# Cross-attention and feed-forward on one core: the second batch's norm turned ahead of the first step, its keys fetched earlier

## The chip, the cores and the metric

The kernel runs on one core of one Trainium2 chip, in one launch. The host only lays data out. The metric is the device time of the launch in microseconds; a median of three runs is given for the kernel before.

## The reference

Four batches of 256 tokens with 512 features go through one block: layer norm, cross-attention to 64 context tokens (32 heads of 16, 8 key heads), residual, layer norm, a gated feed-forward of width 1792, residual. Everything is float32.

```python
def reference(x, ctx, mask, w1, w1_scale, w3, w3_scale, w2, w2_scale):
    x = x + xattn(layernorm(x), ctx, ctx, mask)       # softmax(q k / 4 + mask) v
    xf = layernorm(x).reshape(-1, 512)
    g = linear(xf, w1, w1_scale)                      # weights times a scale per 128x128 block
    u = linear(xf, w3, w3_scale)
    return x + linear(silu(g) * u, w2, w2_scale).reshape(x.shape)
```

`linear` also quantises its input by blocks and multiplies the scale back at once, which leaves the input as it was up to rounding.

## The kernel before

The program is written out by hand for each engine; nothing is reordered, and semaphores alone tie the engines together. Every feed-forward product is split for accuracy: weights and inputs are each kept as a rounded high half and the remainder, the low half, and three matmuls (high by high, low by high, high by low) replace one.

**Steps and slots.** The width of 1792 is cut into 14 chunks of 128, so 4 batches give 56 steps (`STEPS`). A step on TensorE does `g` (12 matmuls of 128x256, lines 491 to 493), then `u` (12), then the output product of two steps earlier (12, lines 509 to 511, `LAG` = 2). Each step has three thirds, called slots; slot s lies in step s // 3. Between the thirds TensorE does a piece of the next batch's attention and norm, at slots fixed in tables: `SCORE`, `SHIFT`, `VALUE` for one group of 128 features of the attention, `NORM_AT` for a norm. A norm has a turn (transposes of `x` into PSUM, line 330), statistics on DVE (line 580), a power of minus one half with a Newton step on POOL (`root_of` in the prologue, `roots_of` later, lines 886 to 910), the normalisation on DVE into `x_tok` (line 602) and the transposes back (line 339). For batch 1 the first norm's turn is at slot 0 and the way back at slot 4.

**Prologue.** Ahead of step 0 batch 0 is done alone: norm, scores in two halves of 128 tokens, exponents on ScalarE (line 775), weighing on DVE (lines 617 to 628), second norm. TensorE fills some waits with matmuls that nobody reads (`warm`, line 318).

**Weights.** A chunk has three pieces (kinds 0, 1, 2 for w1, w3, w2). A piece of 128x512 is loaded by SP into one of two raw buffers per kind, scaled by ScalarE in four instructions (line 801), rounded into `w_hi`, and the remainder goes into `w_lo` on POOL (line 933). SP may load chunk k only when the low half of chunk k - 2 is done (line 279). The first 12 pieces (`EARLY`), chunks 0 to 3, belong to the prologue, and POOL rounds them (line 940) as well; the other 30 of the first pass lie in slots given by `piece_slots`, where ScalarE scales a piece in its slot and rounds kind 0, DVE rounds kinds 1 and 2 a slot later (line 691), and POOL subtracts two slots after ScalarE's. Nine chunks stay on the core (`RING`).

**Order on the queues.** SP issues loads in program order, the keys and values of batch 1 behind the weights of chunks 2 and 3 (lines 302 to 307). POOL does pieces 0 to 7, batch 0's second powers, pieces 8 to 11, the two residual additions `half_add`, and then the steps, in which batch 1's first `roots_of` is at slot 1. ScalarE's prologue has the maxima rows, the exponents and the scalings interleaved (lines 856 to 871). DVE does `gate` (line 665, after ScalarE's tanh, line 832) in a step's second third and `hidden` (line 673) in its last; the maxima of the scores (line 630) follow the gate.

Of the kernel before, what the change touches and what calls it, by code (L numbers as in the profile page):

```python
# [7 lines left out]
F32 = mybir.dt.float32  # L8
# [53 lines left out]

EARLY = 12
LATER = CHUNKS - RING


def piece_slots():
    at = {}
    for m in range(EARLY, 3 * CHUNKS):
        at.setdefault((m - EARLY) * (SLOTS - 4) // (3 * CHUNKS - EARLY), []).append(divmod(m, 3))  # L70
    for k in range(CHUNKS, len(LOADS)):
        p, j = 1 + (k - CHUNKS) // LATER, (k - CHUNKS) % LATER
        for kind in range(3):
            at.setdefault(SLOTS * p + 3 * (3 + 2 * j) + 2 * kind, []).append((k, kind))
    return at
# [6 lines left out]
def nt(b, which, j):  # L82
# [11 lines left out]
VALUE = {at + 5: q for q, at in OCTET_AT.items()}  # L94
NORM_AT = {(1, 0): (0, 4), (1, 1): (32, 37), (2, 0): (34, 40), (2, 1): (SLOTS + 30, SLOTS + 35),
           (3, 0): (SLOTS + 32, SLOTS + 38), (3, 1): (2 * SLOTS + 30, 2 * SLOTS + 35)}
TURN = {turn: norm for norm, (turn, back) in NORM_AT.items()}
BACK = {back: norm for norm, (turn, back) in NORM_AT.items()}

# [5 lines left out]
def build(nc, xq, xr, kd, vd, mask, sel, scales, w1, w3, w2, out):  # L105
    with ExitStack() as ctx:
# [133 lines left out]

        def t_bank(b, which, j):
            if (b, which) == (0, 0):
                return f_ps[:, 2 + j, :]
            return s_ps[:, 2 + j, :] if which == 0 or b == 0 else s_ps[:, j, :]

        def tokens(b, j):
# [10 lines left out]
        def _(sp):  # L257
# [37 lines left out]
            load_values(0)  # L295
            load_x(1)

            for k in range(2, len(LOADS)):
                load_weights(k)
                if k in (5, 9):  # L300
                    load_x((k + 3) // 4)
                if k in (2, 6, 10):
                    load_keys((k + 2) // 4, range(0, 2))
                if k in (3, 7, 11):
                    load_keys((k + 1) // 4, range(2, 4))
                if k in (3, 8, 12):
                    load_values((k + 1) // 4 if k == 3 else k // 4)
                if k >= CHUNKS and (k - CHUNKS) % LATER == RAW - 1:
                    store((k - CHUNKS) // LATER)
# [4 lines left out]
        def _(pe):  # L314
# [5 lines left out]
            def turn(b, which, j):  # L320

                if which == 0:
                    pe.wait_ge(in_x[2 * b + j], 16)
                    if b >= 2:
                        pe.wait_ge(a_done, OCTS * b)
                else:
                    pe.wait_ge(r_done, OCTS * (b + 1))
                dst = t_bank(b, which, j)
# [148 lines left out]
            def hidden_half(n, kind):  # L477
# [5 lines left out]
                if n == 0:  # L483
                    pe.wait_ge(a_done, OCTS)
                pe.wait_ge(w_hi_done[kind], k + 1)
                pe.wait_ge(w_lo_done[kind], k + 1)
# [9 lines left out]
            def output_step(n):  # L496
                b, k = n // CHUNKS, LOAD_OF[n]
                ring = LOADS[k][1]
                if n % CHUNKS == 0 and n > 0:
                    pe.wait_ge(y_taken, 2 * b)  # L500
                pe.wait_ge(w_hi_done[2], k + 1)
                pe.wait_ge(w_lo_done[2], k + 1)
# [51 lines left out]
            for j in range(2):  # L554
                sum_turn_attention(j)
            warm(8)
            back(0, 1, 0)
            back(0, 1, 1)
            warm(5)
            for n in range(STEPS):  # L560
# [5 lines left out]
        def _(dve):  # L566
# [10 lines left out]
            def statistics(b, which, j):  # L577
                k = nt(b, which, j)
                dve.wait_ge(x_turned, k + 1)
                link(dve.bn_stats(stat6[:, k, :], t_bank(b, which, j)))  # L580
# [15 lines left out]
            def normalise(b, which, j):  # L596
                k = nt(b, which, j)
                dve.wait_ge(ln_stat, k + 1)
                dve.wait_ge(ln_rstd, k + 1)
                if k >= 2:  # L600
                    dve.wait_ge(x_back, k - 1)
                dve.tensor_scalar(x_tok[:, k % 2, :], t_bank(b, which, j), mv[:, k, 0:1], rstd[:, k:k + 1],
                                  ALU.subtract, ALU.mult).then_inc(ln_norm, 1)
# [79 lines left out]
            def round_weights(k, kind):  # L683
                c, slot, free = LOADS[k]
                dve.wait_ge(wd_done[kind], OCTS * (k + 1))
                if 3 * (k - 1) + kind < EARLY:

                    dve.wait_ge(w_lo_done[kind], k)
                if free is not None:
# [52 lines left out]
            low_half(0, 0)  # L742
            low_half(0, 1)
            for n in range(STEPS):
                step(n)
# [3 lines left out]
        def _(act):  # L749
# [53 lines left out]
            def round_weights(k, kind):  # L803
                c, slot, free = LOADS[k]
                act.wait_ge(wd_done[kind], OCTS * (k + 1))
                if 3 * (k - 1) + kind < EARLY:

                    act.wait_ge(w_lo_done[kind], k)
                if free is not None:
# [48 lines left out]
            maximum_rows(0)  # L858
            early(2)
            maximum_rows(1)  # L860
# [3 lines left out]
            half_exponent(0, 1)  # L864
            early(3, 4)
            half_exponent(1, 0)
            half_exponent(1, 1)
            early(5, 6, 7, 8, 9, 10)
            high_half(0, 0)
            high_half(0, 1)  # L870
            early(11)
            for n in range(STEPS):
# [5 lines left out]
        def _(pool):  # L878
# [51 lines left out]
            def low(k, kind):  # L930
                slot = LOADS[k][1]
                pool.wait_ge(w_hi_done[kind], k + 1)
                pool.tensor_tensor(w_lo[:, slot, kind, :, :], w_raw[:, kind, k % RAW, :, :], w_hi[:, slot, kind, :, :].bitcast(F32),  # L933
                                   ALU.subtract).then_inc(w_lo_done[kind], 1)

            def early(m):

                k, kind = divmod(m, 3)
                pool.wait_ge(wd_done[kind], OCTS * (k + 1))
                pool.tensor_copy(w_hi[:, LOADS[k][1], kind, :, :], w_raw[:, kind, k % RAW, :, :]).then_inc(w_hi_done[kind], 1)  # L940
                low(k, kind)

            def attention(slot):
                if slot - 1 in TURN:
                    roots_of(*TURN[slot - 1])
# [110 lines left out]
```

## Time and profile before

| | |
|---|---|
| median of three runs | 336.33 us (336.32 to 336.46) |
| profiled execution, whole time | 336.5 us |
| its span on the core | 334.7 us |
| TensorE busy | 320.5 us, 96% of the span |
| weight loads of TensorE | 294.6 us, 88% |
| DVE, ScalarE, POOL busy | 178.5, 191.8, 185.8 us |
| mean granted clock of TensorE | 0.989 of full speed |
| moved by DMA | 29.15 MB, 87 GB/s |

The profile is of one execution, so its times are set against its own 336.5 us, of which 1.8 us lie around the span. In a timeline a row gives the start in microseconds, the length, the engine, the line, the operation with its tiles, how often it occurs in a row, and in brackets how long the engine sat idle before it and on what it waited. Ends of matmuls are modelled and rows of neighbours can overlap a little.

### The profile page before, as it was taken

The page shows a single profiled execution, that of the slowest core. Times are in us where ns is not written, and L with a number is a line of the kernel's source. Part 1 is how long each engine was busy: PE and PEld are TensorE (multiplying, and loading weights), DVE is VectorE, ACT ScalarE, POOL GpSimd, SP SyncE. Part 2 cuts the span into 40 slices and gives each one's busy share as a digit, 9 for nine tenths or more (in the row PEclk, how much of TensorE's full clock was granted, in tenths as well). Part 3 has the DMA queues.
Part 4 walks back from the last instruction along what each step waited for, and adds up shares of the span by engine and source line. Part 5 has one row for each costly group of instructions (what it writes and reads, how often), then busy time and mean ns, then how long its engine had stood idle before and what let it go on. Part 6 is the DMA issues. An engine that isn't in the chain of part 4 may idle for free.

```text
span 334.7 us, 7599 instructions
## 1 busy us (share of the span) xinstructions
PE 320.5 (96%) x2857; PEld 294.6 (88%) x2858; DVE 178.5 (53%) x393; ACT 191.8 (57%) x535; POOL 185.8 (56%) x231
## 2 busy tenths in 40 slices
PE   6889769999999999999999999999999999999995
PEld 3666659899899999988999999988999999999995
DVE  2727456668567836647747546647735423333332
ACT  2479657967877423576556513676556415666630
POOL 3559995867577920355565810364557513666550
PEclk9999797999999999999999999999999999999999
DMA  6744445546524311112122311122222403233001
GB/s 150 247 113 110 135 137 149 147 122 168 141 72 128 95 63 63 33 37 90 65 64 66 94 33 65 31 49 79 66 68 75 112 0 89 70 96 95 1 2 64
DMA packets 30676, 29.15 MB, mean 87 GB/s; under 512 B 12976, under 2 KB 19504, under 8 KB 30640
## 3 DMA queue, kind: packets, MB, share of 16 engines
q1 hardware_dynamic: 29136, 28.34, 29.8%
q10 hardware_dynamic: 1504, 0.33, 0.5%
q8 instruction: 23, 0.38, 0.5%
q14 instruction: 13, 0.11, 0.1%
HBM read 26.56 MB, written 2.10 MB: 86 GB/s over the span
## 4 chain that ended last, share of the span: by engine, by line
PE 82%; DVE 6%; ACT 4%; POOL 3%; issue 3%; DMA 1%; SPq 0%; DVEq 0%; POOLq 0%
PE f_ps L491 16%; PE f_ps L492 15%; PE f_ps L493 15%; PE f_ps L509 8%; PE f_ps L510 7%; PE f_ps L511 7%; PE s_ps L458 2%; PE s_ps L437 2%; PE s_ps L446 2%; ACT w_raw L801 2%; PE s_ps L461 2%; PE s_ps L330 2%; PE s_ps L339 2%; DMA xs<-xr_dram 1%; POOL w_lo L933 1%
## 5 line engine op out<-in xcount | busy, mean ns | idle before, releaser
L933 POOL TENSOR_TENSOR w_lo<-w_raw,w_hi 128x512 fp32r<-128x512 f32 x87 | 111.6, 1289 | 34.8 <-DVE w_hi L691 33.3
L491 PE MATMUL f_ps<-xn_hi,w_hi 128*128 128x256 f32 x448 | 129.8, 290 | 0.7 <-DVE tg L665 0.4
L493 PE MATMUL f_ps<-xn_lo,w_hi 128*128 128x256 f32 x448 | 127.4, 284 | 0.0
L492 PE MATMUL f_ps<-xn_hi,w_lo 128*128 128x256 f32 x448 | 127.2, 284 | 0.0
L801 ACT ACTIVATE w_raw<-w_raw,scl 128x128 f32<-128x128 f32 x348 | 107.9, 391 | 0.0
L491 PEld LDWEIGHTS f_ps<-xn_hi,w_hi 128*128 128x128 f32 x448 | 85.7, 191 | 8.6 <-issue 8.6
L492 PEld LDWEIGHTS f_ps<-xn_hi,w_lo 128*128 128x128 f32 x448 | 85.3, 190 | 0.0
L493 PEld LDWEIGHTS f_ps<-xn_lo,w_hi 128*128 128x128 f32 x448 | 84.9, 190 | 0.0
L953 POOL TENSOR_TENSOR h_lo<-h,h_hi 128x256 fp32r<-128x256 f32 x56 | 41.3, 737 | 71.5 <-ACT h_hi L841 69.2
L665 DVE SCALAR_TENSOR_TENSOR tg<-th,f_ps 128x256 f32<-128x256 f32 x56 | 23.5, 420 | 76.0 <-ACT th L832 75.9
L509 PE MATMUL f_ps<-h_hi,w_hi 128*128 128x256 f32 x224 | 64.0, 286 | 0.0
L510 PE MATMUL f_ps<-h_lo,w_hi 128*128 128x256 f32 x224 | 63.2, 282 | 0.0
L511 PE MATMUL f_ps<-h_hi,w_lo 128*128 128x256 f32 x224 | 63.2, 282 | 0.0
L832 ACT ACTIVATE th<-f_ps 128x256 f32<-128x256 f32 x56 | 21.3, 381 | 63.5 <-PE f_ps L493 63.3
L509 PEld LDWEIGHTS f_ps<-h_hi,w_hi 128*128 128x128 f32 x224 | 42.6, 190 | 2.1 <-issue 2.1
L511 PEld LDWEIGHTS f_ps<-h_hi,w_lo 128*128 128x128 f32 x224 | 42.7, 191 | 0.0
L510 PEld LDWEIGHTS f_ps<-h_lo,w_hi 128*128 128x128 f32 x224 | 42.7, 190 | 0.0
L841 ACT ACTIVATE h_hi<-h 128x256 fp32r<-128x256 f32 x55 | 22.6, 410 | 26.2 <-DVE h L673 26.2
L691 DVE TENSOR_REDUCE w_hi<-w_raw 128x512 fp32r<-128x512 f32 x50 | 34.0, 680 | 3.1 <-ACT w_raw L801 2.9
L673 DVE TENSOR_TENSOR h<-tg,f_ps 128x256 f32<-128x256 f32 x56 | 23.5, 420 | 21.7 <-PE f_ps L493 21.3
L633 DVE TRANSPOSE_TENSOR_REDUCE max<-s_ps 128x32 f32<-128x1024 f32 x12 | 15.0, 1251 | 7.0 <-PE s_ps L437 7.0
L768 ACT ACTIVATE e<-s_ps 128x1024 f32<-128x1024 f32 x12 | 12.3, 1026 | 7.5 <-PE s_ps L446 7.4
(129 smaller groups left out, 302.7 us busy)
## 6 DMA issues: line engine op xcount, KB each, us to landing
w_raw<-w_dram SPq DMA_DIRECT2D x87, 256.0 KB, 2.7
xs<-xr_dram SPq DMA_DIRECT2D x8, 256.0 KB, 4.1
out_dram<-xs SPq DMA_DIRECT2D x8, 256.0 KB, 2.3
kt<-kd_dram SPq DMA_DIRECT2D x28, 32.0 KB, 2.6
vp<-vd_dram SPq DMA_DIRECT2D x16, 16.0 KB, 2.4
e<-mask_dram ACTq DMA_DIRECT2D x1, 128.0 KB, 2.6
kt<-kd_dram ACTq DMA_DIRECT2D x4, 32.0 KB, 2.9
scl<-scales_dram SPq DMA_DIRECT2D x1, 84.0 KB, 2.7
```

The costliest lines, as they stand in the source:

```text
L491: pe.matmul(dst, w_hi[:, ring, kind, o, :], xn_hi[:, b % 2, o, :], start=(o == 0), stop=False)
L492: pe.matmul(dst, w_lo[:, ring, kind, o, :], xn_hi[:, b % 2, o, :], start=False, stop=False)
L493: last = pe.matmul(dst, w_hi[:, ring, kind, o, :], xn_lo[:, b % 2, o, :], start=False, stop=(o == OCTS - 1))
L509: pe.matmul(y, w_hi[:, ring, 2, o, :], hi, start=fresh, stop=False, skip_group_check=True)
L510: pe.matmul(y, w_hi[:, ring, 2, o, :], lo, start=False, stop=False, skip_group_check=True)
L511: last = pe.matmul(y, w_lo[:, ring, 2, o, :], hi, start=False, stop=(n % CHUNKS == CHUNKS - 1), skip_group_check=True)
L665: dve.scalar_tensor_tensor(out=tg[:, :], in0=th[:, :], scalar=1.0, in1=g_ps[:, 0:S], op0=ALU.add, op1=ALU.mult).then_inc(tg_done, 1)
L673: dve.tensor_tensor(h[:, n % 2, :], tg[:, :], u_ps[:, 0:S], ALU.mult).then_inc(h_done, 1)
L691: dve.tensor_reduce(w_hi[:, slot, kind, :, :], w_raw[:, kind, k % RAW, :, :].unsqueeze(3), AX.X, ALU.max).then_inc(w_hi_done[kind], 1)
L801: act.activation(raw[:, o, :], raw[:, o, :], ACT.Copy, scale=scl[:, LOADS[k][0], kind, o:o + 1]).then_inc(wd_done[kind], 1)
L933: pool.tensor_tensor(w_lo[:, slot, kind, :, :], w_raw[:, kind, k % RAW, :, :], w_hi[:, slot, kind, :, :].bitcast(F32), ALU.subtract).then_ ...
L953: pool.tensor_tensor(h_lo[:, n % H_BUFS, :], h[:, n % 2, :], h_hi[:, n % H_BUFS, :].bitcast(F32), ALU.subtract).then_inc(h_lo_done, 1)
```

## The change

Five things are rearranged; what is computed stays the same.

1. TensorE turns batch 1 for its first norm in the prologue, into two PSUM banks that the output product uses later, and DVE takes the statistics right behind batch 0's second norm. Eight and five warm-up matmuls become six and four. The way back stays at slot 4.
2. SP issues batch 1's keys and values ahead of the weights of chunk 2.
3. POOL does batch 0's second powers after seven pieces instead of eight, batch 1's powers ahead of pieces 10 and 11, and the two residual additions in slots 5 and 6.
4. POOL scales the piece (1, 1) itself, and ScalarE's scalings stand in another order around the maxima and the exponents.
5. The other 30 pieces lie in slots 4 to 36 instead of 0 to 36. `w_hi_done` no longer counts the first four chunks, for which POOL's own low half tells that both are done, and the waits that kept its counts in order go.

```diff
-        at.setdefault((m - EARLY) * (SLOTS - 4) // (3 * CHUNKS - EARLY), []).append(divmod(m, 3))
+        at.setdefault(4 + (m - EARLY) * (SLOTS - 8) // (3 * CHUNKS - EARLY), []).append(divmod(m, 3))
...
-NORM_AT = {(1, 0): (0, 4), (1, 1): (32, 37), (2, 0): (34, 40), (2, 1): (SLOTS + 30, SLOTS + 35),
+NORM_AT = {(1, 0): (None, 4), (1, 1): (32, 37), (2, 0): (34, 40), (2, 1): (SLOTS + 30, SLOTS + 35),
...
+            if (b, which) == (1, 0) and turned:
+                return f_ps[:, j, :]
...
             load_x(1)
+            load_keys(1, range(4))
+            load_values(1)
             for k in range(2, len(LOADS)):
                 load_weights(k)
...
-                if k in (2, 6, 10):
+                if k in (6, 10):
                     load_keys((k + 2) // 4, range(0, 2))
...
-                pe.wait_ge(w_hi_done[kind], k + 1)
+                if k >= AHEAD:
+                    pe.wait_ge(w_hi_done[kind], k + 1 - AHEAD)
...
-            warm(8)
+            for j in range(2):
+                turn(1, 0, j)
+            warm(6)
             back(0, 1, 0)
             back(0, 1, 1)
-            warm(5)
+            warm(4)
...
-                dve.wait_ge(wd_done[kind], OCTS * (k + 1))
-                if 3 * (k - 1) + kind < EARLY:
-                    dve.wait_ge(w_lo_done[kind], k)
+                dve.wait_ge(wd_done[kind], scaled(k, kind))
...
             low_half(0, 1)
+            statistics(1, 0, 0)
+            statistics(1, 0, 1)
...
-            early(2)
+            early(2, 3)
             maximum_rows(1)
...
             half_exponent(0, 1)
-            early(3, 4)
             half_exponent(1, 0)
             half_exponent(1, 1)
-            early(5, 6, 7, 8, 9, 10)
+            early(5, 6, 7, 8, 9)
             high_half(0, 0)
             high_half(0, 1)
-            early(11)
+            early(10, 11)
...
+                if (k, kind) == SCALED_BY_POOL:
+                    pool.wait_ge(in_w[kind][k % RAW], 16 * (k // RAW + 1))
+                    link(pool.tensor_tensor(raw, raw, scl[:, LOADS[k][0], kind, :].unsqueeze(2).broadcast_to([P, OCTS, P]), ALU.mult))
...
             def attention(slot):
+                if slot in (5, 6):
+                    half_add(slot - 5)
...
-            for m in range(8):
+            for m in range(7):
                 early(m)
             root_of(2)
             root_of(3)
-            for m in range(8, EARLY):
+            for m in range(7, 10):
                 early(m)
-            half_add(0)
-            half_add(1)
+            roots_of(1, 0)
+            for m in range(10, EARLY):
+                early(m)
```

## Rows read from the trace of the kernel before

**Rows 1.** The page: granted clock of TensorE in 40 slices, in tenths.
```profile
PEclk9999797999999999999999999999999999999999
```

**Rows 2.** Table of stretches: engines' busy us, then granted clock, DMA share, GB/s.
```profile
38.00:39.00 1.00, 1.00 (x5) 0.82 (x4) 0.11 (x1) 1.00 (x4) 1.00 (x2) 0.50 0.79 197
51.00:52.00 1.00, 1.00 (x7) 1.00 (x6) 0.24 (x1) 1.00 (x5) 1.00 (x2) 0.50 0.43 162
120.00:334.70 214.70, 210.96 (x1818) 200.81 (x1816) 106.30 (x240) 110.70 (x305) 98.76 (x114) 1.00 0.20 59
```

**Rows 3.** Timeline of TensorE (start, us, what, idle before), then two chain rows.
```profile
25.20 0.64 PE L401 MATMUL s_ps<-e,vp 128*32 128x128 f32 x16 [1.07 <-ACT e L775]
...
35.38 1.37 PE L339 MATMUL s_ps<-ident,x_tok 128*128 128x128 f32 x8 [2.53 <-DVE x_tok L602]
...
48.55 1.38 PE L339 MATMUL s_ps<-ident,x_tok 128*128 128x128 f32 x8 [2.53 <-DVE x_tok L602]
50.28 0.36 PE L491 MATMUL f_ps<-xn_hi,w_hi 128*128 128x256 f32 x1 [0.35 <-DVE tg L665]
...
38.58 0.21 PE f_ps L491
...
54.54 0.32 PE f_ps L491
```

**Rows 4.** Timeline of POOL, 15 to 56 us.
```profile
23.14 0.61 POOL L940 CAST w_hi<-w_raw 128x512 fp32r<-128x512 f32 x1 [3.26 <-ACT w_raw L801]
...
27.29 0.61 POOL L940 CAST w_hi<-w_raw 128x512 fp32r<-128x512 f32 x1 [0.27 <-ACT w_raw L801]
...
33.03 0.57 POOL L892 TENSOR_TENSOR root<-ve,nhalf 128x1 f32<-128x1 f32 x1
...
34.93 0.19 POOL L898 TENSOR_TENSOR rstd<-root,newton 128x1 f32<-128x1 f32 x1
...
42.75 2.55 POOL L928 TENSOR_TENSOR xs<-xs,att 128x512 f32<-128x512 f32 x2
45.38 0.24 POOL L905 TENSOR_SCALAR ve<-mv 128x2 f32<-128x2 f32 x1
```

**Rows 5.** Timeline of DVE, 10 to 58 us.
```profile
32.11 0.15 DVE L585 TENSOR_SCALAR ve<-mv 128x1 f32<-128x1 f32 x1
...
34.51 1.53 DVE L602 TENSOR_SCALAR x_tok<-s_ps,mv,rstd 128x512 f32<-128x512 f32 x2
...
47.69 1.53 DVE L602 TENSOR_SCALAR x_tok<-s_ps,mv,rstd 128x512 f32<-128x512 f32 x2 [3.43 <-issue]
...
54.62 1.25 DVE L633 TRANSPOSE_TENSOR_REDUCE max<-s_ps 128x32 f32<-128x1024 f32 x1 [0.69 <-PE s_ps L437]
...
57.45 0.42 DVE L647 TENSOR_REDUCE max_rows<-rows 128x256 fp32r<-128x256 f32 x1
```

**Rows 6.** Timeline of ScalarE, 10 to 58 us.
```profile
49.25 1.32 ACT L755 ACTIVATE xn<-s_ps 128x512 f32<-128x512 f32 x2 [3.23 <-PE s_ps L339]
50.46 2.44 ACT L801 ACTIVATE w_raw<-w_raw,scl 128x128 f32<-128x128 f32 x8
```

**Rows 7.** SP's timeline; keys' tile (ns min, median, max); weights' time to landing.
```profile
11.43 1.27 SPq L261 DMA_DIRECT2D xs<-xr_dram  x2
...
L267 SPq DMA_DIRECT2D kt<-kd_dram x12: 567/608/1448, 2.6 to 31.6; - x12
...
DMA to landing us min/median/max: 2.4/2.9/5.2
```

**Rows 8.** Timelines of POOL and then TensorE, 100 to 122 us.
```profile
105.22 0.22 POOL L905 TENSOR_SCALAR ve<-mv 128x2 f32<-128x2 f32 x1 [1.72 <-DVE mv L582]
...
112.86 1.30 POOL L933 TENSOR_TENSOR w_lo<-w_raw,w_hi 128x512 fp32r<-128x512 f32 x1
...
114.26 0.36 PE L491 MATMUL f_ps<-xn_hi,w_hi 128*128 128x256 f32 x1
...
116.20 0.36 PE L491 MATMUL f_ps<-xn_hi,w_hi 128*128 128x256 f32 x1 [0.27 <-issue]
```

More of the change, by code:

```diff
@@ L63 @@
 EARLY = 12
+AHEAD = EARLY // 3
+SCALED_BY_POOL = (1, 1)
 LATER = CHUNKS - RING
@@ L94 @@
 VALUE = {at + 5: q for q, at in OCTET_AT.items()}
-NORM_AT = {(1, 0): (0, 4), (1, 1): (32, 37), (2, 0): (34, 40), (2, 1): (SLOTS + 30, SLOTS + 35),
+NORM_AT = {(1, 0): (None, 4), (1, 1): (32, 37), (2, 0): (34, 40), (2, 1): (SLOTS + 30, SLOTS + 35),
            (3, 0): (SLOTS + 32, SLOTS + 38), (3, 1): (2 * SLOTS + 30, 2 * SLOTS + 35)}
-TURN = {turn: norm for norm, (turn, back) in NORM_AT.items()}
+TURN = {turn: norm for norm, (turn, back) in NORM_AT.items() if turn is not None}
 BACK = {back: norm for norm, (turn, back) in NORM_AT.items()}
@@ L239, in half_out, with t_bank, scaled @@
             return [s_ps[:, 2 - 2 * j + k, :] for k in range(2)]
-        def t_bank(b, which, j):
+        def t_bank(b, which, j, turned=False):
             if (b, which) == (0, 0):
                 return f_ps[:, 2 + j, :]
+            if (b, which) == (1, 0) and turned:
+                return f_ps[:, j, :]
             return s_ps[:, 2 + j, :] if which == 0 or b == 0 else s_ps[:, j, :]
+        def scaled(k, kind):
+            return OCTS * (k + 1 - (kind == SCALED_BY_POOL[1] and k >= SCALED_BY_POOL[0]))
         def tokens(b, j):
@@ L301, in _ @@
                     load_x((k + 3) // 4)
-                if k in (2, 6, 10):
+                if k in (6, 10):
                     load_keys((k + 2) // 4, range(0, 2))
-                if k in (3, 7, 11):
+                if k in (7, 11):
                     load_keys((k + 1) // 4, range(2, 4))
-                if k in (3, 8, 12):
-                    load_values((k + 1) // 4 if k == 3 else k // 4)
+                if k in (8, 12):
+                    load_values(k // 4)
                 if k >= CHUNKS and (k - CHUNKS) % LATER == RAW - 1:
@@ L327, in turn @@
                     pe.wait_ge(r_done, OCTS * (b + 1))
-                dst = t_bank(b, which, j)
+                dst = t_bank(b, which, j, True)
                 for o in range(OCTS):
@@ L500, in output_step @@
                     pe.wait_ge(y_taken, 2 * b)
-                pe.wait_ge(w_hi_done[2], k + 1)
+                if k >= AHEAD:
+                    pe.wait_ge(w_hi_done[2], k + 1 - AHEAD)
                 pe.wait_ge(w_lo_done[2], k + 1)
@@ L579, in statistics @@
                 dve.wait_ge(x_turned, k + 1)
-                link(dve.bn_stats(stat6[:, k, :], t_bank(b, which, j)))
+                link(dve.bn_stats(stat6[:, k, :], t_bank(b, which, j, True)))
                 if b > 0:
@@ L601, in normalise @@
                     dve.wait_ge(x_back, k - 1)
-                dve.tensor_scalar(x_tok[:, k % 2, :], t_bank(b, which, j), mv[:, k, 0:1], rstd[:, k:k + 1],
+                dve.tensor_scalar(x_tok[:, k % 2, :], t_bank(b, which, j, True), mv[:, k, 0:1], rstd[:, k:k + 1],
                                   ALU.subtract, ALU.mult).then_inc(ln_norm, 1)
@@ L804, in round_weights @@
                 c, slot, free = LOADS[k]
-                act.wait_ge(wd_done[kind], OCTS * (k + 1))
-                if 3 * (k - 1) + kind < EARLY:
-                    act.wait_ge(w_lo_done[kind], k)
+                act.wait_ge(wd_done[kind], scaled(k, kind))
                 if free is not None:
@@ L931, in low @@
                 slot = LOADS[k][1]
-                pool.wait_ge(w_hi_done[kind], k + 1)
+                pool.wait_ge(w_hi_done[kind], k + 1 - AHEAD)
                 pool.tensor_tensor(w_lo[:, slot, kind, :, :], w_raw[:, kind, k % RAW, :, :], w_hi[:, slot, kind, :, :].bitcast(F32),
@@ L938, in early @@
                 k, kind = divmod(m, 3)
-                pool.wait_ge(wd_done[kind], OCTS * (k + 1))
-                pool.tensor_copy(w_hi[:, LOADS[k][1], kind, :, :], w_raw[:, kind, k % RAW, :, :]).then_inc(w_hi_done[kind], 1)
-                low(k, kind)
+                raw = w_raw[:, kind, k % RAW, :, :]
+                if (k, kind) == SCALED_BY_POOL:
+                    pool.wait_ge(in_w[kind][k % RAW], 16 * (k // RAW + 1))
+                    link(pool.tensor_tensor(raw, raw, scl[:, LOADS[k][0], kind, :].unsqueeze(2).broadcast_to([P, OCTS, P]), ALU.mult))
+                else:
+                    pool.wait_ge(wd_done[kind], scaled(k, kind))
+                hi = w_hi[:, LOADS[k][1], kind, :, :]
+                link(pool.tensor_copy(hi, raw))
+                pool.tensor_tensor(w_lo[:, LOADS[k][1], kind, :, :], raw, hi.bitcast(F32),
+                                   ALU.subtract).then_inc(w_lo_done[kind], 1)
             def attention(slot):
+                if slot in (5, 6):
+                    half_add(slot - 5)
                 if slot - 1 in TURN:
```

## The prediction

> **What bounds the kernel now.** I read four views, in this order. The table of stretches says which engine is the limit: from 120 us to the end TensorE is busy 210.96 of 214.70 us at full clock, and what is missing is the tail after the last matmul [rows 2]. So nothing can be won there except by removing matmuls, and the change removes none. The row of granted clock over the span has two dips, in the fifth and the seventh slice [rows 1]; the table of stretches shows them as 0.50 at 38 to 39 and at 51 to 52 us [rows 2], which is 1.2 GHz instead of 2.4. TensorE's timeline tells what came ahead of each: 2.53 us without work before the transposes of line 339 at 35.38, and again 2.53 us at 48.55; an idle of 1.07 us at 25.20 was followed by no fall [rows 1, 3]. Both waits end on `x_tok`, the normalised tokens, and the timelines of POOL and DVE say who was late. At 33.03 POOL takes the power for batch 0's second norm, although its input was ready at 32.26 and the first half of it a microsecond sooner; it was in the weights' rounding [rows 4, 5]. At 45.38 it begins batch 1's norm, behind two additions that start at 42.75, and `x_tok` follows at 47.69 [rows 4, 5]. So the prologue and the first two steps are bound by POOL's order, everything after by TensorE.
>
> **The sum, as milestones of TensorE.** I walk the new program order up to `u` of step 2, which starts at 54.54 now [rows 3], and then look for what is late next. A slot is a third of a step; twelve matmuls of a half step take 1.44 us at full clock (0.12 each).
>
> 1. Weights of the prologue. POOL idles 3.26 us before its fourth piece, waiting for ScalarE's scaling [rows 4]. ScalarE now scales that piece before its second row of maxima, so the fourth piece starts at 19.9 instead of 23.14. The fifth piece, (1, 1), POOL now scales itself. The trace has no POOL product with a broadcast operand: its nearest rows are the addition over 128x512, two in 2.55 us, and the 0.24 us for a tiny one [rows 4]; I take 1.3 us, with 0.25 and 2.6 as ends. A piece's copy and subtraction take 1.91 (from one piece's start to the next), so (1, 1) is done at 25.1, between 24.1 and 26.4. The sixth piece waited for ScalarE until 27.29 [rows 4]; ScalarE has one piece fewer to scale, so not later than that. Seven pieces are then done by 31.1 at the latest, by 29.4 if ScalarE is early. That hides the price of the product at either end.
>
> 2. Batch 0's second norm. Two of its exponents now run before two scalings, so TensorE's 1.07 us idle at 25.20 moves behind them, but the weighing on DVE, which it then waits for, ends when it did: about 0.15 us won. The variances are ready at 31.05 and 32.1 (32.26 now, [rows 5]). POOL starts the second power at 32.15 at the soonest, and needs from there to the end of `rstd` 1.55 us (33.03 to 35.12 for both powers and the rest, less 0.54 for the first, [rows 4]): 33.7. `x_tok` of the second half runs 33.85 to 34.6 instead of to 36.04 [rows 5]: 1.45 us sooner. Transposes, ScalarE's high half and DVE's low half follow as now, so that the low half ends at 36.7; of the five warm-up matmuls, which ran at half clock to 38.58 and ended last, four are left and are over by 36.2. Step 0 starts at 36.8 instead of 38.58 [rows 3]: **1.8 us**.
>
> 3. Batch 1's turn of 0.87 us leaves step 0 for the wait at 32 us, where two of eight warm-up matmuls make way: it costs nothing there. With it gone and the clock up, 48 matmuls take 5.8 us, against 7.3 from 38.58 to 45.87: **1.5 us**. That `u` of step 1 ends at 42.6.
>
> 4. Batch 1's norm. Its statistics end on DVE at 38.4, behind batch 0's low half and before anything waits for DVE. POOL reaches it after three pieces at 3 x 1.91 from 33.7, so at 39.4; from the first of its instructions to `x_tok` are 2.31 us (45.38 to 47.69, [rows 4, 5]): 41.7, and both halves are done at 43.25. TensorE's two transposes follow to 43.9, and `g` of step 2 starts there, against 50.28 [rows 3]. The wait between is 1.3 us instead of 4.4: **3.1 us**. POOL and TensorE arrive nearly together, so a faster TensorE would wait here.
>
> 5. Clock. `g` of step 2 and the scores behind it took 4.26 us, 50.28 to 54.54 [rows 3], mostly at half clock; with no idle of 2.5 us ahead of them they take 2.64: **1.6 us**. So `u` of step 2 starts at 46.55, 8.0 us sooner.
>
> What is late next. The two additions now stand in slots 5 and 6 of POOL, ahead of the first low half of a step's hidden part (h of step 1) and of chunk 4. POOL ends its prologue at 45.45; h of step 0 is ready at 46.2 (needed at 48.0), h of step 1 at 50.7 (52.5), chunk 4 at 49.95 (55): covered, by 1.8 us at the least; if that cover were gone, each us would cost one. The waits that go (for chunk 4's rounding, on the low halves of chunk 3) cost nothing either way: those subtractions end at 42.75 [rows 4], and chunk 4 is now scaled only from slot 4 on, at 41.6.
>
> ScalarE is not covered. From slot 4 its queue holds a tanh, a scaling and rounding, two copies of 0.65 each, two scalings at 1.22 [rows 6], a rounding of h, and only then tanh of step 2: 41.25 + 6.55 = 47.8, where `g` ended at 45.35. DVE takes the maxima only after that gate, at 48.2, and needs 3.25 us for them (54.62 to 57.87, [rows 5]): 51.45. TensorE wants them at 50.9, and then h of step 2, behind a rounding on DVE, at 52.5 instead of 51.4: **1.2 us given back** (0 to 2).
>
> The pieces' slots. Thirty pieces now lie in slots 4 to 36 instead of 0 to 36. Until slot 30 they come later by up to four slots, with three or more to spare. At the end one more falls behind batch 1's second norm: chunk 13's first subtraction is now the fourth on POOL after that norm, where it was the third. The norm cannot start sooner, as it waits 1.72 us for the statistics of a turn that TensorE issues [rows 8]. Chunk 13's first low half ends at 114.16 now and `g` of step 13 starts at 114.26; `u` waits again and starts at 116.20 [rows 8]. Both are on POOL's edge already, so one more subtraction of 1.27 us goes straight onto the path: **1.2 us given back** (0 if POOL's queue is earlier than I think). The rest is TensorE's.
>
> Sum: 1.8 + 1.5 + 3.1 + 1.6 - 1.2 - 1.2 = 5.6 us. The profiled execution took 336.5 us (334.7 of span and 1.8 around it), which is 0.2 above the median of 336.33; so 330.9 in its terms and **330.7 us** as a median.
>
> SP's queue. Eight key and four value loads now go ahead of chunk 2. They take about 0.61 us of issue each [rows 7]: 7.4 us from 12.7, so chunk 2 is issued from 20.1 and lands at 23 (median 2.9 us, [rows 7]), where ScalarE wants it at 25.5. The cover is 2 us. A load of 32 KB of keys in 128-byte runs lands in about the time of 256 KB of weights [rows 7]. The Trainium skill, "DMA: Bandwidth & Descriptors", Specifications, gives 512 bytes as the least transfer for line rate; that agrees, and it speaks against putting short runs ahead of long ones. What it would make of the time here is the third rival.
>
> **The rivals.** First: the clock falls once more. My schedule leaves TensorE idle three times between 33.0 and 36.8, 0.9, 0.3 and 0.6 us, 1.8 in all. One idle of 1.07 let the clock stand, single ones of 2.53 did not [rows 1, 3]; this lies between. A fall cost 12 matmuls about 1.2 us and what follows a little more, 1.4 to 1.7 in all: **332.3 us**. The waits of step 13 could set off the same.
>
> Second: neither of the two returns shows, because ScalarE and POOL absorb them: 336.3 - 8.0 = **328.3 us**, with one of them 329.5.
>
> Third, and slower than before: the loads ahead of chunk 2. One key load took 1.448 us to issue [rows 7]; if all twelve did, chunk 2 would be issued at 30.1 and, landing after 5.2 us (the longest, [rows 7]), be there at 35.3. POOL's sixth to seventh piece and the norm behind them wait from 27 us on, one for one: 8 us lost against 5.6 won, so **339 us**. It costs something from a landing at 27, and is slower than before from 33. Against it: the median row gives 23.
>
> Fourth: the norm moved is not what TensorE waits for. Then only the clock and the prologue's order count, some 2 us: **334.5**. Against it stands the order on POOL, additions and then norm, without a gap [rows 4].
>
> **How the numbers follow.** My forecast, 330.7, gets 0.45; the clock 0.22; no returns 0.13; only a small part of the gain 0.08; a loss from SP's queue or another late transfer 0.07; about nothing 0.05. The range from 328.0 to 334.0 leaves out the last three, most of them above. 0.2% is about what a measurement of this kernel can tell from no change. Faster 0.88, the same 0.05, slower 0.07.
>
> **What the profile of after would show.** TensorE's idle before line 339 at 35 and 48 us under 1 us and no clock of 0.50 after 30 us; POOL's `ve` for batch 1 near 39.4; `g` of step 2 near 44; line 832 of step 2 two us behind its `g`; and, near 107 to 110, `g` and `u` of step 13 each right behind a POOL subtraction, TensorE idle more than a microsecond. I am wrong if POOL waits long for ScalarE before piece six, or if the first weights of chunk 2 land after 27 us, or if TensorE idles in steps 4 to 12.

## The result and the profile after

The changed kernel takes 331.29 us (median of four runs, 331.21 to 332.02) against 336.39 (336.32 to 336.66) on the same chip: a ratio of 0.9848, with a 95% interval of 0.9832 to 0.9864. That is 5.1 us less (1.5%), where 5.6 were forecast.

The page of the changed kernel, TensorE's busy time and then its granted clock in 40 slices:

```profile
PE 315.7 (96%) x2854; PEld 290.8 (88%) x2855; DVE 178.5 (54%) x393; ACT 191.2 (58%) x531; POOL 186.4 (57%) x232
...
PEclk9999999999999999999999999999999999999999
```

The two dips of [rows 1] are gone. TensorE's timeline of the changed kernel answers to [rows 3]; the transposes back are line 352 here, `g` and `u` line 505, the scores' shift line 459:

```profile
33.32 0.66 PE L352 MATMUL s_ps<-ident,x_tok 128*128 128x128 f32 x4 [0.69 <-DVE x_tok L619]
34.31 0.66 PE L352 MATMUL s_ps<-ident,x_tok 128*128 128x128 f32 x4 [0.33 <-DVE x_tok L619]
...
36.42 0.36 PE L505 MATMUL f_ps<-xn_hi,w_hi 128*128 128x256 f32 x1 [0.60 <-issue]
...
42.35 1.37 PE L352 MATMUL s_ps<-ident,x_tok 128*128 128x128 f32 x8
43.48 0.36 PE L505 MATMUL f_ps<-xn_hi,w_hi 128*128 128x256 f32 x1
...
46.21 0.39 PE L505 MATMUL f_ps<-xn_hi,w_hi 128*128 128x256 f32 x1
...
50.93 0.73 PE L459 MATMUL s_ps<-max_rows,rowsel 128*128 128x256 f32 x4
52.07 0.36 PE L505 MATMUL f_ps<-xn_hi,w_hi 128*128 128x256 f32 x1 [0.41 <-DVE h L690]
```

The two waits of 2.53 us have become 0.69 and 0.33 ahead of step 0, and next to nothing ahead of batch 1's way back at 42.35. Step 0 starts at 36.42, `g` of step 2 at 43.48, `u` of step 2 at 46.21 (54.54 before). Two waits are new, ahead of the shift at 50.93 (its matmuls could have started at 50.62) and ahead of `u` of step 3 at 52.07.

POOL's timeline of the changed kernel, beside [rows 4]: its own product, the sixth piece, the two powers of batch 0, and the first instruction of batch 1's powers:

```profile
21.45 1.04 POOL L954 TENSOR_TENSOR w_raw<-w_raw,scl 128x512 f32<-128x512 f32 x1
...
25.35 0.61 POOL L958 CAST w_hi<-w_raw 128x512 fp32r<-128x512 f32 x1 [0.82 <-ACT w_raw L817]
...
30.79 0.57 POOL L904 TENSOR_TENSOR root<-ve,nhalf 128x1 f32<-128x1 f32 x1 [1.57 <-DVE ve L602]
31.80 0.55 POOL L906 TENSOR_TENSOR root<-ve,nhalf 128x1 f32<-128x1 f32 x1 [0.44 <-DVE ve L602]
...
39.18 0.24 POOL L917 TENSOR_SCALAR ve<-mv 128x2 f32<-128x2 f32 x1
```

POOL's long wait of 3.26 us is gone, and what it waits for now is the variance on DVE, twice. Batch 1's norm starts at 39.18 instead of 45.38.

ScalarE and DVE of the changed kernel around step 2's tanh (line 845), beside [rows 5, 6]:

```profile
44.25 2.44 ACT L817 ACTIVATE w_raw<-w_raw,scl 128x128 f32<-128x128 f32 x8
46.59 0.40 ACT L854 ACTIVATE h_hi<-h 128x256 fp32r<-128x256 f32 x1
46.90 0.36 ACT L845 ACTIVATE th<-f_ps 128x256 f32<-128x256 f32 x1
```

```profile
47.29 0.42 DVE L682 SCALAR_TENSOR_TENSOR tg<-th,f_ps 128x256 f32<-128x256 f32 x1 [1.05 <-ACT th L845]
...
50.45 0.42 DVE L664 TENSOR_REDUCE max_rows<-rows 128x256 fp32r<-128x256 f32 x1
```

Eight scalings, a rounding of h, and then the tanh at 46.90, though `g` had ended at 45.0; the gate on DVE follows at 47.29, and the maxima it holds up end at 50.87.

Steps 12 and 13, TensorE and then POOL of the changed kernel, beside [rows 8]:

```profile
103.50 0.36 PE L505 MATMUL f_ps<-xn_hi,w_hi 128*128 128x256 f32 x1 [0.28 <-issue]
...
108.25 0.36 PE L505 MATMUL f_ps<-xn_hi,w_hi 128*128 128x256 f32 x1 [0.78 <-issue]
...
110.19 0.36 PE L505 MATMUL f_ps<-xn_hi,w_hi 128*128 128x256 f32 x1 [0.26 <-issue]
```

```profile
98.00 0.23 POOL L917 TENSOR_SCALAR ve<-mv 128x2 f32<-128x2 f32 x1 [2.31 <-DVE mv L599]
...
105.62 2.53 POOL L945 TENSOR_TENSOR w_lo<-w_raw,w_hi 128x512 fp32r<-128x512 f32 x2
...
108.79 2.54 POOL L945 TENSOR_TENSOR w_lo<-w_raw,w_hi 128x512 fp32r<-128x512 f32 x2
```

POOL takes batch 1's second powers at 98.00, behind a wait of 2.31 us, and batch 2's first after them; two subtractions follow at 105.62, and `g` of step 13 starts at 108.25, as the second of them ends. From the end of the matmul before to the start of the next, with 0.12 us for a matmul, TensorE waits 0.44, 0.94 and 0.42 us.

### The profile page after: what moved, and what is told of

It reads as the page before. It is cut to its first block, busy times and chain, and to the rows that moved or that the text cites. A ratio compares the mean times of both kernels' runs of the same rounds, so it can differ in the third digit from the quotient of the medians.

```text
span 329.2 us, 7584 instructions
## 1 busy us (share of the span) xinstructions
PE 315.7 (96%) x2854; PEld 290.8 (88%) x2855; DVE 178.5 (54%) x393; ACT 191.2 (58%) x531; POOL 186.4 (57%) x232
## 4 chain that ended last, share of the span: by engine, by line
PE 82%; DVE 8%; POOL 3%; ACT 3%; issue 2%; DMA 1%; SPq 0%; DVEq 0%; POOLq 0%
PE f_ps L505 16%; PE f_ps L506 14%; PE f_ps L507 14%; PE f_ps L524 8%; PE f_ps L525 7%; PE f_ps L526 7%; PE s_ps L471 2%; PE s_ps L459 2%; PE s_ps L450 2%; PE s_ps L474 2%; PE s_ps L352 2%; ACT w_raw L817 1%; DMA xs<-xr_dram 1%; PE s_ps L343 1%; POOL w_lo L959 1%
## 5 line engine op out<-in xcount | busy, mean ns | idle before, releaser
L945 POOL TENSOR_TENSOR w_lo<-w_raw,w_hi 128x512 fp32r<-128x512 f32 x75 | 96.1, 1289 | 30.0 <-DVE w_hi L705 29.9
L505 PEld LDWEIGHTS f_ps<-xn_hi,w_hi 128*128 128x128 f32 x448 | 84.7, 189 | 10.3 <-issue 8.6
L506 PEld LDWEIGHTS f_ps<-xn_hi,w_lo 128*128 128x128 f32 x448 | 84.4, 188 | 0.0
```

Of the source, the lines that this page charges most:

```text
L505: pe.matmul(dst, w_hi[:, ring, kind, o, :], xn_hi[:, b % 2, o, :], start=(o == 0), stop=False)
L506: pe.matmul(dst, w_lo[:, ring, kind, o, :], xn_hi[:, b % 2, o, :], start=False, stop=False)
```

## The experiments

The kernels were timed on different chips, so they are put side by side by their ratio to the kernel before, which ran beside each of them. A second measure leaves the start and the end of the program out: the trace's time from the first matmul of step 0 to the last matmul of all. It is 288.36 us in the changed kernel. Lines of code are those of the changed kernel unless said otherwise.

| kernel | median us | ratio to before (95%) | step 0 to last matmul, us |
|---|---|---|---|
| changed kernel | 331.29 | 0.9848 (0.9832 to 0.9864) | 288.36 |
| e1_gate | 330.61 | 0.9834 (0.9808 to 0.9860) | 287.30 |
| e2_tail | 328.98 | 0.9785 (0.9760 to 0.9811) | 286.32 |
| e3_both | 327.64 | 0.9747 (0.9720 to 0.9775) | 285.29 |
| e4_no_warm | 332.69 | 0.9895 (0.9865 to 0.9926) | 289.61 |
| e5_norm_late | 336.21 | 1.0002 (0.9989 to 1.0016) | 292.93 |
| e6_keys_late | 331.08 | 0.9851 (0.9830 to 0.9872) | 288.35 |
| e7_act_scales | 331.05 | 0.9846 (0.9826 to 0.9865) | 288.33 |
| e8_eight_first | 331.41 | 0.9856 (0.9838 to 0.9874) | 288.18 |
| e9_slots_old | 331.71 | 0.9876 (0.9856 to 0.9896) | 290.02 |
| e10_norm_alone | 332.98 | 0.9909 (0.9890 to 0.9929) | 289.38 |
| e11_both_eight | 327.34 | 0.9739 (0.9716 to 0.9762) | 284.84 |
| e12_act_order | 331.50 | 0.9867 (0.9848 to 0.9885) | 288.37 |

**The norm, put back (e5_norm_late).** This asks whether the norm is the gain or only the order of the prologue.

```diff
-NORM_AT = {(1, 0): (None, 4), ...
+NORM_AT = {(1, 0): (0, 4), ...
...
-            for j in range(2):
-                turn(1, 0, j)
-            warm(6)
+            warm(8)
...
-            statistics(1, 0, 0)
-            statistics(1, 0, 1)
...
-            roots_of(1, 0)
```

> Batch 1's first norm goes back to where it was: turn at slot 0, statistics and powers at slot 1, eight fillers instead of six; additions still in slots 5 and 6 and everything else of the change kept. Theory (this norm is most of the gain): POOL takes its powers only behind pieces (3, 1) and (3, 2), near 42.9, x_tok follows at 45.2; g of step 2 starts near 47.3 instead of 43.5, and with 3 us of idle ahead of it the clock falls once (1.4 us); ScalarE has time to catch up, so the 0.9 us in step 3 go: 331.3 + 3.8 + 1.4 - 0.9 = 335.6. Rival (the order of the prologue is the gain, the norm is not waited for): under 332.5.

The whole gain is gone. It is 0.6 us more than expected, as `x_tok` comes at 45.75 and `g` of step 2 at 48.10, where 45.2 and 47.3 were worked out. TensorE's timeline of this kernel shows the old wait ahead of batch 1's way back, longer than before, and the granted clock read 0.50 from 48 to 50 us:

```profile
46.61 1.84 PE L352 MATMUL s_ps<-ident,x_tok 128*128 128x128 f32 x8 [3.23 <-DVE x_tok L617]
```

From step 0 to the end it takes 4.57 us more than the changed kernel. The fourth rival of the prediction, that TensorE doesn't wait for this norm, is out.

**The norm alone (e10_norm_alone).** On the kernel before, so its lines are those with the few new ones.

```diff
-NORM_AT = {(1, 0): (0, 4), ...
+NORM_AT = {(1, 0): (None, 4), ...
...
-            warm(8)
+            for j in range(2):
+                turn(1, 0, j)
+            warm(6)
...
+            statistics(1, 0, 0)
+            statistics(1, 0, 1)
...
-            for m in range(8, EARLY):
+            for m in range(8, 10):
+                early(m)
+            roots_of(1, 0)
+            for m in range(10, EARLY):
                 early(m)
```

> The kernel before with one part of the change alone: batch 1's turn in the prologue with six and four fillers, its statistics behind batch 0's low half, its powers ahead of pieces (3, 1) and (3, 2). Keys, ScalarE's order, POOL's scaling and pieces before batch 0's powers, the additions and the slots stay as before. Theory (the norm is most of the gain, the rest makes room for it): powers near 39.8, x_tok at 42.1, the way back is not waited for; what binds then is ScalarE's old slots (tanh of step 1 near 45, g of step 2 near 46 instead of 50.3) and POOL, whose additions and first pieces put the low half of h of step 0 at 51.6 where TensorE wants it at 50.1: 331.5 to 332.6, 332.0. Rival (the parts only work together): 334 or more.

Measured were 332.98 us, above the expected 331.5 to 332.6, a ratio of 0.9909: 3.1 of the 5.1 us (0.9% of 336.4). TensorE's timeline of this kernel:

```profile
35.13 1.38 PE L341 MATMUL s_ps<-ident,x_tok 128*128 128x128 f32 x8 [2.09 <-DVE x_tok L606]
...
45.27 1.37 PE L341 MATMUL s_ps<-ident,x_tok 128*128 128x128 f32 x8 [0.41 <-DVE x_tok L606]
47.00 0.36 PE L493 MATMUL f_ps<-xn_hi,w_hi 128*128 128x256 f32 x1 [0.35 <-DVE tg L669]
```

The way back waits 0.41 us and `g` of step 2 starts at 47.00, where 46 was expected. What the expectation left out is at 35.13: 2.09 us of idle time were enough to bring the clock to 0.50 between 37 and 40 us. From step 0 to the last matmul the norm alone is within 1.0 us of the whole change, a fallen clock included. The rest of the difference lies outside that stretch: step 0 starts 1.5 us later in this profile (37.96 against 36.42), and the last store lands 0.7 us sooner.

**ScalarE's order (e12_act_order).** Which part of the prologue's order makes step 0 start sooner?

```diff
-            early(2, 3)
+            early(2)
             maximum_rows(1)
...
             half_exponent(0, 1)
+            early(3)
             half_exponent(1, 0)
```

> ScalarE scales piece (1, 0) behind the first two exponents again, not ahead of the second maxima rows; all else is the changed kernel. Theory (POOL's idle time ahead of its fourth piece is what held batch 0's norm): POOL waits some 3 us ahead of the fourth piece, three pieces and its own product follow, and the first power moves from 30.8 to about 31.9, the second from 31.8 to 32.4; step 0 starts 0.6 us later after the first turn: 331.3 + 0.6 = 331.9. Rival (the whole gain ahead of step 0 hangs on this order, and the later exponents count too): 1.8 us more, 333.1. Rival (it too is covered): 331.3.

POOL's timeline of this kernel, its fourth piece and batch 0's two powers:

```profile
23.41 0.61 POOL L959 CAST w_hi<-w_raw 128x512 fp32r<-128x512 f32 x1 [3.49 <-ACT w_raw L817]
...
32.20 0.57 POOL L905 TENSOR_TENSOR root<-ve,nhalf 128x1 f32<-128x1 f32 x1
32.74 0.55 POOL L907 TENSOR_TENSOR root<-ve,nhalf 128x1 f32<-128x1 f32 x1
```

The wait ahead of the fourth piece is back, and the powers are late as expected. Measured from POOL's first piece (14.12 here, 13.80 in the changed kernel), the second power is 0.62 us later and step 0 starts 0.64 us later; the ratio says 0.6 us as well, with intervals that overlap. Not all of it need be the order: in the eight profiles of kernels that have the changed kernel's order and seven pieces, the second power comes 17.99 to 18.35 us after the first piece, against 18.62 here. So the order is worth 0.3 to 0.6 us. The time from step 0 on is the same.

**POOL's product (e7_act_scales), eight pieces (e8_eight_first), the keys (e6_keys_late).** Three parts undone one at a time.

```diff
-SCALED_BY_POOL = (1, 1)
+SCALED_BY_POOL = (99, 1)
...
-            early(5, 6, 7, 8, 9)
+            early(4, 5, 6, 7, 8, 9)
```

> ScalarE scales piece (1, 1) again, ahead of (1, 2); all else is the changed kernel. Theory (POOL has 1.6 us of idle time ahead of batch 0's second powers, and the second of them waits for its variance anyway): the first power starts 0.2 us later, at 31.0, the second does not move; the same, 331.3 within 0.3. Rival (POOL's chain from its first piece to the powers is the path): 1 us or more slower.

```diff
-            for m in range(7):
+            for m in range(8):
                 early(m)
...
-            for m in range(7, 10):
+            for m in range(8, 10):
```

> POOL does eight pieces ahead of batch 0's second powers again, not seven; all else is the changed kernel. Theory (an eighth piece fits into POOL's idle time ahead of the powers): the first power moves from 30.8 to 31.1, the second does not; batch 1's powers come 1.5 us sooner and the way back of its norm no longer waits: 0.2 to 0.4 us less, 331.0. Rival (the eighth piece delays batch 0's norm as in the kernel before): 0.5 to 1.5 us more.

```diff
-            load_keys(1, range(4))
-            load_values(1)
...
-                if k in (6, 10):
+                if k in (2, 6, 10):
...
-                if k in (7, 11):
+                if k in (3, 7, 11):
...
-                if k in (8, 12):
-                    load_values(k // 4)
+                if k in (3, 8, 12):
+                    load_values((k + 1) // 4 if k == 3 else k // 4)
```

> Batch 1's keys and values go back behind the weights of chunks 2 and 3; all else is the changed kernel. Theory (SP's queue is covered either way: the keys are wanted at 45, the weights of chunk 2 at 25): the same, 331.3 within 0.3. Rival A (short runs ahead of chunk 2 delay it and cost time): faster, by up to 0.8 us, the time for which POOL waits for the sixth piece. Rival B (the keys would be late behind weights that wait for POOL): scores of batch 1 wait at 45 us, slower by a microsecond or more.

None of the three can be told from the changed kernel. For the product and the keys that was expected, and the third rival is out. In the changed kernel SP takes 5.74 us for the eight key loads and 2.53 for the four value loads and issues chunk 2 at 21.08; its first piece lands at 24.51, and ScalarE takes it at 25.20. The cover was 0.7 us and not the 2 us of the prediction, which had the issue at 20.1 and the landing at 23. In the profiles of e3_both and e9_slots_old it was not enough: ScalarE waited 0.73 and 0.80 us for a piece of chunk 2. Yet step 0 started 22.63 us after POOL's first piece in both, against 22.62 in the changed kernel. In e9_slots_old it was POOL's seventh piece, and of POOL's idle time ahead of the powers 1.37 us were still left; in e3_both it was the eighth, which POOL takes behind the powers. The Trainium skill ("DMA: Bandwidth & Descriptors", Specifications) gives 512 bytes as the least transfer for line rate. The keys' runs of 128 bytes are shorter, and they cost the kernel nothing here, whichever side of chunk 2 they are on; that is a matter of room behind SP's queue and says nothing against the rule. For the eight pieces 0.2 to 0.4 us less were expected, and the median does not show them. TensorE's timeline of e8_eight_first, `g` of step 2 and the shift of step 3:

```profile
43.26 0.36 PE L505 MATMUL f_ps<-xn_hi,w_hi 128*128 128x256 f32 x1
...
50.98 0.74 PE L459 MATMUL s_ps<-max_rows,rowsel 128*128 128x256 f32 x4 [0.43 <-DVE max_rows L664]
```

`g` starts 6.62 us after step 0 instead of 7.06, so the gain of 0.4 us is there; but the shift now waits 0.43 us for its maxima, as step 2's tanh is still at 46.94. ScalarE's queue took half of it back: from step 0 to the last matmul 0.18 us are left.

**ScalarE's queue (e1_gate) and POOL's tail (e2_tail).** The two times given back, each taken away alone.

```diff
-        at.setdefault(4 + (m - EARLY) * (SLOTS - 8) // (3 * CHUNKS - EARLY), []).append(divmod(m, 3))
+        i = m - EARLY
+        at.setdefault(7 if i == 2 else 4 + i * (SLOTS - 8) // (3 * CHUNKS - EARLY), []).append(divmod(m, 3))
```

> One piece, (4, 2), is scaled in slot 7 behind step 2's tanh instead of in slot 6 ahead of it; all else is the changed kernel. Theory (the wait in step 3 is ScalarE's queue: the tanh stands behind two scalings, DVE's maxima behind the gate): the tanh of step 2 starts some 1.2 us sooner, near 45.6; maxima follow at 46.2; TensorE's waits ahead of the shift and ahead of u of step 3 (0.3 and 0.6 us) go; 0.8 to 0.9 us less, 330.4. Rival (the maxima alone are too long, or the rounding on DVE is what is late): the waits stay, 331.3.

ScalarE's timeline of this kernel, the rounding of h and step 2's tanh (line 846):

```profile
45.87 0.40 ACT L855 ACTIVATE h_hi<-h 128x256 fp32r<-128x256 f32 x1
46.18 0.36 ACT L846 ACTIVATE th<-f_ps 128x256 f32<-128x256 f32 x1
```

The tanh comes 0.7 us sooner than in the changed kernel, 1.2 us sooner after the start of step 0 (9.30 instead of 10.48), and both waits in step 3 are gone. From step 0 to the end it is 1.06 us less; the ratio says 0.5 us less, with intervals that overlap.

```diff
-        at.setdefault(4 + (m - EARLY) * (SLOTS - 8) // (3 * CHUNKS - EARLY), []).append(divmod(m, 3))
+        at.setdefault(4 + (m - EARLY) * (SLOTS - 10) // (3 * CHUNKS - EARLY), []).append(divmod(m, 3))
```

> The thirty pieces lie in slots 4 to 34 instead of 4 to 36; all else is the changed kernel. Theory (steps 12 and 13 wait for POOL's subtractions of chunk 13, which stand behind batch 1's second powers and batch 2's first): two subtractions now come ahead of the second powers that came behind them, so TensorE's three waits of 0.44, 0.94 and 0.42 us go: 1.8 us less, 329.5. Rival (ScalarE is too full when pieces lie denser, and tanh comes late in steps 4 to 10): waits of u or g appear there, and 331 or more is left.

TensorE's waits of line 505 after 20 us in this kernel, in total, times and longest; the first is the one just ahead of step 0, the second is in step 3:

```profile
PE f_ps L505 <- issue: 0.6, 1, 0.6
PE f_ps L505 <- DVE h L690: 0.4, 1, 0.4
```

The three waits of steps 12 and 13 are gone and none has come in their place: 2.04 us less from step 0 to the end, and a ratio of 0.9785, outside the interval of the changed kernel. So POOL's order there was the cause, and ScalarE bears pieces that lie closer.

**Both (e3_both), and with eight pieces first (e11_both_eight).**

```diff
-        at.setdefault(4 + (m - EARLY) * (SLOTS - 8) // (3 * CHUNKS - EARLY), []).append(divmod(m, 3))
+        i = m - EARLY
+        at.setdefault(4 + i if i < 2 else 7 + (i - 2) * 28 // 27, []).append(divmod(m, 3))
```

> The two edits of the pieces' slots together: 4, 5, then 7 to 35. If both waits are as the theory says and independent, the gains add up: 0.9 and 1.8 us less, 328.6. If ScalarE is near its limit with a piece in nearly every slot, the one gives back what the other wins: 330 to 331.

The gains add up: 1.06 and 2.04 make 3.10, and 3.07 are measured from step 0 to the end. The waits that TensorE has left after 20 us, in total, times and longest, in e3_both:

```profile
PE s_ps L426 <- DVE att L645: 1.0, 1, 1.0
PE s_ps L353 <- DVE x_tok L620: 1.0, 2, 0.7
PE f_ps L506 <- issue: 0.6, 1, 0.6
```

All of them lie ahead of the first matmuls of step 0.

> The slots 4, 5, 7 to 35 and eight pieces ahead of batch 0's second powers together, on the changed kernel. With eight pieces first, g of step 2 came 0.4 us sooner after the start of step 0, and ScalarE's queue gave it back ahead of the shift of step 3. Theory: with that queue shortened the 0.4 us stay: 327.9 - 0.4 = 327.5, and no wait ahead of the shift. Rival (something else in step 3 takes it back): 327.9.

It takes e3_both's slots and the edit of e8_eight_first. From step 0 to the end it is 0.45 us less than e3_both, as expected, and the wait ahead of the shift is gone. Its median of 327.34 us is the best here: 0.9739 of the kernel before, some 1.1% below the changed kernel, whose interval it doesn't touch. Against e3_both the medians alone don't tell.

**The old slots (e9_slots_old).** What did starting the pieces at slot 4 buy?

```diff
-        at.setdefault(4 + (m - EARLY) * (SLOTS - 8) // (3 * CHUNKS - EARLY), []).append(divmod(m, 3))
+        at.setdefault((m - EARLY) * (SLOTS - 4) // (3 * CHUNKS - EARLY), []).append(divmod(m, 3))
```

> The thirty pieces lie in slots 0 to 36 again; all else is the changed kernel. Theory: the end is won, the start is lost. In steps 12 and 13 TensorE's waits fall from 1.8 to some 0.6 us, as in the kernel before. But pieces in slots 0 to 3 stand on ScalarE ahead of the tanh of steps 0 and 1 and wait for loads that wait for POOL (piece (5, 0) lands near 42): tanh of step 0 near 39.7 instead of 38.1, tanh of step 1 near 44.7 instead of 41.0, g of step 2 near 45.5 instead of 43.5. Sum: 331.3 - 1.2 + 2.1 + 0.7 = 332.9. Rival (moving the slots only cost the time in step 13): 330.1.

TensorE's timeline of this kernel, where `g` waits for the gate of step 0 and of step 1, and then the shift; under it ScalarE's tanh of step 0 and a scaling that waits for its load:

```profile
40.10 0.35 PE L505 MATMUL f_ps<-xn_hi,w_hi 128*128 128x256 f32 x1 [1.12 <-DVE tg L682]
...
44.86 0.36 PE L505 MATMUL f_ps<-xn_hi,w_hi 128*128 128x256 f32 x1 [0.78 <-DVE tg L682]
...
53.22 0.74 PE L459 MATMUL s_ps<-max_rows,rowsel 128*128 128x256 f32 x4 [1.08 <-DVE max_rows L664]
```

```profile
39.13 0.37 ACT L845 ACTIVATE th<-f_ps 128x256 f32<-128x256 f32 x1
...
47.69 1.29 ACT L817 ACTIVATE w_raw<-w_raw,scl 128x128 f32<-128x128 f32 x4 [0.99 <-DMA w_raw<-w_dram]
```

From step 0 to the end it is 1.66 us more (1.6 expected), with the waits where they were expected. The ratio says 0.9 us more, and the intervals just overlap: in this profile step 0 starts 0.55 us sooner and the last store lands 0.7 us sooner than in the changed kernel's, which the second measure leaves out. So the size is less sure than the sign of each wait. The end gains what the first theory said: 0.7 us of waits in step 13 and none in step 12.

**No fillers (e4_no_warm).** The fillers' result is not read by anything.

```diff
             for j in range(2):
                 turn(1, 0, j)
-            warm(6)
             back(0, 1, 0)
             back(0, 1, 1)
-            warm(4)
```

> The six and the four matmuls that fill waits of TensorE ahead of step 0 are left out (nobody reads their result). TensorE is then idle for 2.0, 0.3 and 1.6 us between 31.3 and 36.4. Theory (the clock falls to 1.2 GHz after such idle time, and a fall costs 1.4 to 1.7 us): granted clock 0.50 for some microseconds after 36, step 0 slower, 332.7 to 333.0. Rival (the fillers are not needed): clock stays at 1.00, 331.3.

TensorE's timeline of this kernel ahead of step 0, and the table of stretches, where the last but two column is the granted clock:

```profile
33.41 0.66 PE L352 MATMUL s_ps<-ident,x_tok 128*128 128x128 f32 x4 [1.99 <-DVE x_tok L617]
...
36.53 0.55 PE L505 MATMUL f_ps<-xn_hi,w_hi 128*128 128x256 f32 x1 [1.46 <-ACT xn_hi L776]
```

```profile
37.00:38.00 1.00, 1.00 (x7) 1.00 (x7) 0.93 (x4) 1.00 (x4) 0.92 (x3) 0.50 0.50 193
38.00:39.00 1.00, 1.00 (x6) 1.00 (x6) 0.05 (x1) 0.04 (x1) 1.00 (x1) 0.50 0.70 147
```

Idle times of 1.99, 0.34 and 1.46 us bring the clock to 1.2 GHz between 36 and 40 us. The price is 1.25 us from step 0 to the end, less than the 1.4 to 1.7 that had been taken for a fall, and 1.6 by the ratio. So the first rival was a real danger, and the fillers keep it off; in the changed kernel idle times of 0.69, 0.33 and 0.60 us did not bring it about.

## Why the prediction came out

By its own steps, in the order of the sum:

1. Prologue's weights. POOL's product took 1.04 us, between the bounds of 0.25 and 2.6 and less than the 1.3 taken. As said, it is hidden; e7_act_scales shows that it is not needed either.
2. Batch 0's second norm: 1.8 us forecast. Measured from POOL's first piece (14.09 before, 13.80 after), step 0 starts 24.49 us later before and 22.62 after: 1.87. Of this, 1.48 is the second power (19.48 us after the first piece before, 18.00 after); the rest is that the fillers, at full clock, no longer end last. The working put the power down to ScalarE's order and POOL's. e12_act_order shows 0.3 to 0.6 us for ScalarE's order, and e8_eight_first nothing for seven pieces instead of eight once that order is changed. In e10_norm_alone, which leaves both orders and POOL's product as before, the power is at 19.49 us again. So these carry it together; how they share the rest no run shows.
3. The turn and the clock, 1.5 forecast: 36.42 to 42.25 is 5.83 us against 7.29, so 1.46.
4. Batch 1's norm, 3.1 forecast: 42.25 to 43.48 is 1.23 us against 4.41, so 3.18. e5_norm_late shows that all that is won after step 0 hangs on it.
5. The clock in step 2, 1.6 forecast: 43.48 to 46.21 is 2.73 against 4.19, so 1.46. (`u` of step 2 starts at 54.47 in the timeline of before; 54.54 in [rows 3] is from its chain.)
6. ScalarE's queue gives back 1.02 us where 1.2 were forecast: `u` of step 2 is 8.26 us sooner than before, the output product in step 3 is 7.24. The two waits are 0.87 of it (0.31 and 0.56). The place and the cause were as said, and e1_gate shows both; the tanh came 0.9 us sooner than worked out, 46.9 and not 47.8, partly because step 0 started 0.4 us sooner.
7. POOL's tail gives back 1.23 us where 1.2 were forecast: the 7.24 us stand until step 12 and are 6.01 from `g` of step 13 to the last matmul. Three waits of 1.80 us against 0.67 before are 1.13 of it. Two of the three places were named. The one ahead of `u` of step 12, 0.44 us, was not: the piece (12, 1) is late there too. The prediction had named an idle TensorE in steps 4 to 12 as a sign of being wrong, so this step missed a place. The size came out because `g` of step 13 starts when POOL ends the subtraction that had been named.

The terms make 1.87 + 1.46 + 3.18 + 1.46 - 1.02 - 1.23 = 5.72 us, with 5.6 forecast. With the 0.29 us by which POOL's first piece starts earlier that is the 6.0 us by which the last matmul is sooner (330.78 and 324.78). The step that failed is a small one that was not in the sum: that start and end stay as they are. From the last matmul to the end of the span the profile has 4.47 us instead of 3.88, and around the span 2.05 instead of 1.83. That is 0.8 us, and it makes 5.2 us of 6.0 (336.5 to 331.3 in the profiled executions). SP issues the two last stores as soon after the last matmul as before, first before, then after:

```profile
331.17 1.04 SPq L286 DMA_DIRECT2D out_dram<-xs  x2
```

```profile
325.17 1.04 SPq L297 DMA_DIRECT2D out_dram<-xs  x2
```

From the end of the last issue to the landing it is 2.05 us before and 2.64 after. Over all profiles here it is 2.27 to 2.65 in the eight kernels whose pieces lie in slots 4 to 36 and 1.88 to 2.05 in the six others; what makes the difference was not tested.

Of the rivals, the second did not come, as neither time given back was absorbed. Its number, 328.3, is near what one gets when both are taken away: e3_both has 327.64.

## What to carry over

When every engine works in a fixed order, ask of each wait not only who is late but what stands ahead of the late instruction on its queue: here taking one norm's turn, statistics and six short instructions of POOL out from behind the first step, two weight pieces and two additions was worth more than all other parts (3.1 of 5.1 us by itself). A schedule table that is shifted to relieve its start loads its end, so look for the place there where an engine already waits with no slack (a consumer that starts as its producer ends), and cost the move at one full instruction for each that slips behind it. And undo the parts one by one afterwards: the norm, ScalarE's order, the fillers and the slots carry the gain or its cost here, and POOL's product, the seventh piece and the earlier keys can each be left out unnoticed (the move of the additions was not tried by itself).

## What the runs showed of the hardware

TensorE's clock fell to 1.2 GHz after idle times that are each shorter than the 2.53 us of the kernel before: one of 2.09 us in e10_norm_alone, and 1.99, 0.34 and 1.46 us close together in e4_no_warm. It stood after 0.69, 0.33 and 0.60 us in the changed kernel, and in e12_act_order after 1.37 us in one piece and 0.60 us behind it:

```profile
34.55 1.37 PE L352 MATMUL s_ps<-ident,x_tok 128*128 128x128 f32 x8 [1.37 <-DVE x_tok L619]
```

The start of the program is not the same in every execution of unchanged code. The four fillers behind the first turn took 1.91 us in the profiled execution of before and 1.03 in that of after, though the granted clock reads 1.00 there in both. First before, then after:

```profile
7.45 1.91 PE L318 MATMUL s_ps<-h 128*128 128x512 bf16 x4
```

```profile
7.08 1.03 PE L331 MATMUL s_ps<-h 128*128 128x512 bf16 x4
```

The landing of the first load differs as well: TensorE's first turn starts between 5.33 and 5.89 us in the profiles here. Step 0 starts up to a microsecond apart in executions of the same prologue (35.87 in e9_slots_old, 36.88 in e1_gate). Edits of half a microsecond are therefore better read between two points of the trace than from medians.
